# Attention, output projection and routed FFN on 8 cores: split chunk loads and a longer lead of the statistics pass

**Profile.** One profiled execution on the slowest core, in us unless ns is written; L12 is line 12 of the kernel. 1 busy time (PEld: TensorE's weight loads), 2 busy tenths in 40 slices (PEclk: granted clock), 3 DMA queues, 4 the chain that ended last, 5 costly groups with the idle time before them and its releaser, 6 DMA issues.

```text
span 4267.0 us, 52005 instructions; the slowest of 8 cores (4245.2 to 4267.0 us)
## 1 busy us (share of the span) xinstructions
PE 3836.0 (90%) x15185; PEld 1364.1 (32%) x15488; DVE 2268.9 (53%) x4060; ACT 1393.1 (33%) x1578; POOL 187.8 (4%) x303
## 2 busy tenths in 40 slices
PE   6999999999789999999999999999999999875653
PEld 2444444444312222222222222222222222332221
DVE  0000000000078888787888888887888873136554
ACT  1111111111114444444444444444444444012111
POOL 0000000000000000000000000000000000000000
PEclk9999999999859898898988889898998889987776
DMA  9444944495110110011000001000010103232002
GB/s 140 71 68 79 163 74 79 79 147 90 59 30 1 26 26 11 16 26 25 1 26 25 16 11 26 25 3 24 26 25 1 26 5 55 40 59 40 1 40 119
DMA packets 196284, 192.35 MB, mean 45 GB/s; under 512 B 79154, under 2 KB 187826, under 8 KB 192434
## 3 DMA queue, kind: packets, MB, share of 16 engines
q0 software_dynamic: 95408, 88.20, 15.8%
q1 hardware_dynamic: 100610, 100.81, 7.8%
HBM read 218.30 MB, written 58.72 MB: 65 GB/s over the span
## 4 chain that ended last, share of the span: by engine, by line
PE 80%; DVE 7%; issue 6%; DMA 4%; ACT 2%; DVEq 0%; ACTq 0%; POOL 0%; POOLq 0%; SPq 0%
PE psB L524 10%; PE psF L346 10%; PE psA L497 6%; PE psA L490 6%; PE psC L497 6%; PE psC L490 6%; PE psB L199 5%; PE psF L199 5%; PE psC L199 5%; PE psD L671 5%; DVE pa L357 4%; PE psC L229 4%; PE psF L229 3%; PE psB L229 3%; PE psE L843 2%
## 5 line engine op out<-in xcount | busy, mean ns | idle before, releaser
L357 DVE TENSOR_REDUCE pa<-psF 128x1 f32<-128x512 f32 x2048 | 1317.9, 685 | 1513.8 <-PE psF L346 1485.6
L346 PE MATMUL psF<-AB 128*128 128x512 bf16 x2002 | 717.1, 430 | 61.3 <-DVE pa L357 33.8
L474 ACT ACTIVATE AB<-psA 128x1024 bf16<-128x1024 f32 x512 | 524.4, 1024 | 713.6 <-PE psA L497 679.1
L474 ACT ACTIVATE AB<-psC 128x1024 bf16<-128x1024 f32 x512 | 524.4, 1024 | 618.9 <-PE psC L497 583.9
L524 PE MATMUL psB<-AB 128*128 128x512 bf16 x1996 | 613.8, 408 | 4.0 <-DVE pa L357 1.1
L422 DVE TENSOR_TENSOR acc<-acc,AB 128x1024 bf16<-128x1024 bf16 x768 | 526.0, 685 | 34.8 <-ACT AB L474 28.4
L490 PE MATMUL psA<-X,onesmb 1*128 1x512 bf16 x1024 | 341.6, 416 | 33.4 <-ACT obuf L447 30.7
L490 PE MATMUL psC<-X,onesmb 1*128 1x512 bf16 x1024 | 341.1, 415 | 30.3 <-ACT obuf L447 27.9
L346 PEld LDWEIGHTS psF<-AB 128*128 128x128 bf16 x2048 | 217.0, 106 | 446.6 <-issue 293.6
L497 PE MATMUL psA<-AB 128*128 128x512 bf16 x990 | 337.7, 424 | 6.3 <-issue 4.5
L497 PE MATMUL psC<-AB 128*128 128x512 bf16 x992 | 337.1, 422 | 6.1 <-issue 3.8
(11 more groups left out here) (81 smaller groups left out, 2045.1 us busy)
## 6 DMA issues: line engine op xcount, KB each, us to landing
C<-xTb POOLq DMA_DIRECT2D x20, 2048.0 KB, 25.0
kdram<-B SPq DMA_DIRECT2D x8, 2048.0 KB, 10.8
vdram<-B SPq DMA_DIRECT2D x32, 512.0 KB, 2.8
AB<-kdram SPq DMA_DIRECT2D x32, 512.0 KB, 3.8
AB<-vdram SPq DMA_DIRECT2D x32, 512.0 KB, 4.3
y<-obuf SPq DMA_DIRECT2D x16, 1024.0 KB, 3.9
AB<-wkT POOLq DMA_DIRECT2D x4, 2048.0 KB, 31.2
AB<-wvT POOLq DMA_DIRECT2D x4, 2048.0 KB, 31.7
```

What stands on the lines that cost most here:

```text
L346: r.op("tensor", lambda eng, ga=ga, qh=qh, par=par, j=j, c=c: eng.matmul(psF[:, (ga % 2) * 512:(ga % 2 + 1) * 512], qbuf(par)[:, qh * 1024 ...
L357: r.op("vector", lambda eng, ga=ga, scc=scc: eng.reduce_max(pa[:, scc:scc + 1], psF[:, (ga % 2) * 512:(ga % 2 + 1) * 512], axis=AX.X), [(S ...
L474: r.op("scalar", lambda eng, gk=gk, slot=slot: eng.activation(ring(gk), slot[:, :], AF.Exp), [(S_["exp"], 1)])
```

**Timings so far.**

| what | value |
|---|---|
| time, median of 2 runs | 4577.59 us (4562.15 to 4593.03) |
| the profiled execution's own time | 4268.54 us |
| span of the profiled core | 4267.0 us |
| PE (TensorE matmul) busy | 3836.0 us, 90% |
| DVE (VectorE) busy | 2268.9 us, 53% |
| ACT (ScalarE) busy | 1393.1 us, 33% |
| mean granted TensorE clock, cores | 0.891 to 0.895 |
| attention, in the profiled execution | about 1169 to 3600 us |
| output projection | about 3600 to 3867 us |

**Reference program.**

```python
# x: (4, 4096, 2048) float32, 16 heads of 128
xq, xk, xv = x @ wq.T, x @ wk.T, x @ wv.T            # split into heads
scores = einsum('bqhd,bkhd->bhqk', xq, xk)           # not scaled
out = einsum('bhqk,bkhd->bqhd', softmax(scores), xv) # heads joined again
x = layernorm(x + out @ wo.T)
# 8 experts of rank 64, the one with the largest router probability
h = einsum('nd,erd->ner', x, A)
y = einsum('ner,eor->neo', h, B) / 64
x = layernorm(x + y[chosen expert] * its probability)
```

**Modification.** Each load of a chunk into a buffer C during the output projection becomes four loads of a quarter each, with a semaphore for each buffer and quarter. The matmuls of the first query tile wait for the quarter of the weights that they read, and the adds wait for a quarter of the residual at every fourth query tile. Apart from that, pass A runs 100 groups ahead instead of 96, and the transfers of its maxima are issued two positions earlier.

```diff
--- before.py
+++ after.py
@@ -126,7 +126,8 @@
     semnames = ("wA wAf x0 x1 xf0 xf1 mmP1 evP1 sp kv0 kv1 kvg0 kvg1 sc exp avf "
                 "bc nrm c0 c1 c2 op r1 st1 sq1 vch sch n1 tx "
                 "asc ard stq xrg xr csd dnb rcp lnr xg0 xg1 xg2 xg3 xg4 xg5 xg6 xg7 "
-                "txev txes wF h lg co mk yy x2 n2 out ld0 ld0g").split()
+                + "".join(f"c{s}p{p} " for s in range(3) for p in range(4))
+                + "txev txes wF h lg co mk yy x2 n2 out ld0 ld0g").split()
     S_ = {n: Sem(e(nc.semaphore(f"s_{n}")), n) for n in semnames}
 
     r = Rec()
@@ -531,7 +532,7 @@
     emit_loads(0)
     emit_loads(1)
     r.wait("tensor", S_["ld0"], lds0)
-    for ga in range(96):
+    for ga in range(100):
         emit_passA_mm(ga)
         emit_passA_dve(ga)
         if ga == 63:
@@ -548,17 +549,17 @@
             if p == 64 * (hh - 1):
                 emit_loads(hh)
         for j in range(4, 8):
-            if p == 4 * (j - 4) + 4:
+            if p == max(0, 4 * (j - 4) + 2):
                 emit_stat_dma(1, j)
         for vhg in range(2, NVH):
             for j in range(8):
-                if p == 32 * (vhg - 2) + 20 + 4 * j:
+                if p == 32 * (vhg - 2) + 18 + 4 * j:
                     emit_stat_dma(vhg, j)
 
         if kt == 4 and vh >= 1:
             emit_den(vh - 1)
         emit_scoresB(vh, kt)
-        ga0 = 2 * (p + 48)
+        ga0 = 2 * (p + 50)
         if ga0 + 1 < 2048:
             emit_passA_mm(ga0)
             emit_passA_mm(ga0 + 1)
@@ -608,6 +609,7 @@
         knd, g = item
         return (S_["op"], 16 * (g + 1)) if knd == "wo" else (S_["r1"], 16 * (g + 1))
 
+    c_piece = {}
     for i, (knd, g) in enumerate(slot_items):
         slot = i % 3
         if slot_uses[slot] == 0:
@@ -616,16 +618,15 @@
             sem, v = item_consumed(slot_items[i - 3])
             r.wait("gpsimd", sem, v)
         src = woT if knd == "wo" else xnat
-        r.op("gpsimd", lambda eng, slot=slot, g=g, src=src: eng.dma_start(
-            C_[slot][:, :], dap(src, g * 512, [[D, 128], [128 * D, 16], [1, 512]])),
-            [(S_["c" + str(slot)], 16)])
+        for pc in range(4):
+            ps = S_[f"c{slot}p{pc}"]
+            r.op("gpsimd", lambda eng, slot=slot, g=g, src=src, pc=pc: eng.dma_start(
+                C_[slot][:, pc * 2048:(pc + 1) * 2048],
+                dap(src, g * 512 + pc * 4 * 128 * D,
+                    [[D, 128], [128 * D, 4], [1, 512]])),
+                [(ps, 16)])
+            c_piece[((knd, g), pc)] = (ps, ps.n)
         slot_uses[slot] += 1
-    c_counts = {}
-    cnt = [0, 0, 0]
-    for i, item in enumerate(slot_items):
-        slot = i % 3
-        cnt[slot] += 16
-        c_counts[item] = cnt[slot]
 
     def ln_finalize(r_s1, r_s2, r_a, r_b, lo=0, n=16):
         def rng(base):
@@ -661,11 +662,12 @@
     for g in range(4):
         swo = slot_of[("wo", g)]
         sxr = slot_of[("xr", g)]
-        r.wait("tensor", S_["c" + str(swo)], c_counts[("wo", g)])
         for qt in range(16):
             half = opidx % 2
             r.wait("tensor", S_["r1"], opidx - 1)
             for dc in range(16):
+                if qt == 0 and dc % 4 == 0:
+                    r.wait("tensor", *c_piece[(("wo", g), dc // 4)])
                 incs = [(S_["op"], 1)] if dc == 15 else []
                 r.op("tensor", lambda eng, g=g, qt=qt, dc=dc, half=half, swo=swo:
                      eng.matmul(psD[:, half * 512:(half + 1) * 512],
@@ -673,8 +675,8 @@
                                 C_[swo][:, dc * 512:(dc + 1) * 512],
                                 start=(dc == 0), stop=(dc == 15)), incs)
             r.wait("vector", S_["op"], opidx + 1)
-            if qt == 0:
-                r.wait("vector", S_["c" + str(sxr)], c_counts[("xr", g)])
+            if qt % 4 == 0:
+                r.wait("vector", *c_piece[(("xr", g), qt // 4)])
             r.op("vector", lambda eng, g=g, qt=qt, half=half, sxr=sxr:
                  eng.tensor_add(A_[qt][:, g * 512:(g + 1) * 512],
                                 psD[:, half * 512:(half + 1) * 512],
```

**Effect.** New time over old: 0.9957, so close to no change.

The changed kernel takes 4258.07 us (median of 19 runs, 4242.28 to 4765.67). The kernel before, timed again beside it, takes 4481.99 us (median of 18, 4267.96 to 4651.84). So measured the ratio is 0.9957, with a 95% interval of 0.9942 to 0.9971, and the kernel before takes 4268 to 4275 us. The change gains 0.43%, about 18 us. The first two executions of the kernel before, 4562 and 4593 us, whose median of 4577.6 us the prediction started from, lie 7% above that.

A forecast was written before the change was run, and what follows sets the result against it. The output projection was taken as bound by the tensor engine, except for stalls at column groups 1 to 3 awaiting the residual. Saving 33 us, less 1.4 us for the lead, gave -32 us from 4577.6: 4546 us, range 4500 to 4585.

The forecast's parts named there:

- The starting time: Whole kernel: the sum was subtracted from the timed 4577.6 us, 7% longer than the profiled execution, without scaling for that.
- The quarters: Output projection, starts of column groups 1 to 3: first add after about 7.4 us, about 1 us left each, 33 us saved.
- the quarters of the weights: Output projection: splitting the weight chunks gives nothing, since no wait of the tensor engine there is put down to them.
- The lead: Pass A: four more groups before the first position cost 3.1 us, the last positions give back 1.7 us; net about +1.4 us.
- The strongest way to slower: Projection loads: quarters served side by side or each paying 2.8 us; stalls stay and grow 25 us, about 4604 us.

**Why the prediction missed.**

The forecast was 32 us less, 4546 us, in a range of 4500 to 4585 us. Measured were 18 us less (ratio 0.9957) and 4258 us. Two terms of the sum failed: the time that it started from, and the price of running pass A (the pass that computes the row maxima ahead of time) 100 groups ahead instead of 96. The main cause of the small gain is the second: the quartered loads took 35.4 us off the slowest core, and the longer lead gave 14.1 us back.

**The starting time was wrong.** The forecast subtracted from 4577.6 us, the median of two executions, though the profiled execution of the same kernel had taken 4268.5 us. The two were 7% longer, and the kernel before, timed beside the changed one, took 4268 to 4275 us in the executions that the ratio of 0.9957 is formed from. The profiled execution was the one to start from. This alone put the time outside the range.

**The quarters were right, their sum in part by luck.** The forecast was that the whole 2 MB chunk of the residual is what VectorE's adds wait for, that its first quarter would be there after 7.4 us and the later ones ahead of their adds, and that 33 us would come free. The first quarter landed after 7.75 us on the slowest core, the adds still waited only three times, the projection went from 260.1 to 225.1 us in the mean of the cores, and with the quarters alone the mean core took 4227.5 us instead of 4260.9, 33.4 less (from 24 cores). But the 33 us were meant as waits of TensorE, taken from the slowest core, the worst of the eight. In the mean of the cores TensorE's waits for the adds fell by 28.7 us, from 30.4 to 1.7. The other 6.3 us of the projection's 35.0 go with a term that the forecast did not have: the granted clock over the projection was 0.92 to 0.94 before, with three stalls, and 0.99 after, without them. That the quarters of the weights give nothing follows from the trace of before, in which TensorE never waited for them; they were not run apart.

**The lead was mis-sized.** The forecast had 3.1 us for four more groups ahead, less 1.7 us at the end, so 1.4 us net. With the longer lead alone, and whole chunks, the mean core took 10.9 us more (4271.8 instead of 4260.9 us) and the slowest 14.3 us more (4288.2 instead of 4273.9 us), at a ratio of 1.0044 (1.0028 to 1.0060). On top of the quarters it cost 8.0 and 14.1 us (4235.5 instead of 4227.5, and 4252.6 instead of 4238.5 us; the figures of the quarters alone come from few executions, 24 cores and two slowest cores). The forecast treated the attention as a sum of full TensorE time in which groups can be moved, and took the clock for the same in both kernels. What the profiles show in its place:

- The granted clock at the end of the attention. After the pause at the change to the last half head TensorE is at 1.2 GHz. With the attention in its old order it was back at 2.4 GHz after about 14 or 31 us, on each of 16 profiled cores. In the changed kernel it stayed at 1.2 GHz on two cores of eight until the attention was over, 80 us on, and from the end of pass A to the projection they needed 124.5 us where another core needed 93.9 for the same instructions. From the start of pass A to the projection these two took 2455 and 2458 us, and the other six 2430.0 us in the mean, just as the cores of the kernel before (2430.1). So in this profile the whole cost of the lead lies in that stretch. A core that is late by 30 us hardly moves the mean, but eight cores race and the slowest counts. With 96 groups ahead and whole chunks the spans have a standard deviation of 9.7 us, in the changed kernel 12.3, with the lead alone 13.9.
- More waiting inside the attention, which did not lengthen it here. Moved by two positions, pass A let TensorE stand idle 91 to 97 us instead of 84 to 86 between 1240 and 3490 us with the lead alone, waiting for maxima of VectorE and for exponentials of ScalarE. In the changed kernel it was 96 to 102 us, and yet the six cores without the long stretch took no longer over the attention than before. With 104 groups ahead the idle time was back at 87 us and the kernel slower still.

What sets off the long stretch is shown only in part. It isn't the number of groups ahead (92 had it on three cores of eight, 104 on five), nor where pass A ends (with the old end restored two cores of eight still had it), nor the quarters (alone, none of eight). What stays is that the changed moment at which TensorE pauses decides it; this is argued, not shown. And the profile of the lead alone had no such core, though its mean core was 9.0 us longer than in the profile of the kernel before. That part of the cost is spread over all stages, 3.4 us at most in one, and its cause stays open.

The Trainium skill, page "TensorE: Matmul & The Clock Gate", section "What's actually happening", says that the low clock is the default and that activity releases it. The trace agrees for most cores. It doesn't for the late ones: from 3560 to 3590 us TensorE was busy for all of 30.00 us and the clock stayed at 0.50. The Trainium skill, same page, section "Seeing it yourself", warns that the records of the clock can be unreliable, tells of a clock stuck low for 50 us and more, and advises a cross-check. Here the matmuls confirm the records: 67 in 30 us at the low clock against 100 in 25 us.

**The strongest way to slower did not happen.** It was that the quarters are served side by side or pay their fixed cost in turn, for 25 us more. The adds' wait for transfers fell from 51.2 to 22.3 us on the slowest cores.

**What to carry to other kernels.**

A stall at a stage's start which the chain of waits lays on one large transfer can be priced well: the first piece's landing time against the work already buffered. Splitting the load gave 33 us of the 33 forecast, though 6 us of the projection's gain go with the clock, which no longer fell at the stalls. A move of work within a stream that is tight on several engines cannot be priced by adding up its instructions: run the parts of such a change apart, and here only the quarters would have been kept. When the time is that of the slowest of many cores, look at the spread of their spans and the granted clock by stage, and start from executions whose time agrees with the profile.

**What was not expected of the hardware.**

- TensorE can stay at 1.2 GHz for 80 us while it is busy without a gap, and on other cores of the same execution come back after 14 us, on the same instructions. In the changed kernel it cost 30 us on each of two cores. With the old end of pass A restored, the two profiled cores that had it were the two late ones, at 4252 and 4254 us against 4222 to 4238 us.
- A small VectorE operation right behind the operation whose result it reads costs more in waiting (0.17 us) than it lasts (0.16 us). With the 256 of them issued two positions later (100 groups ahead, whole chunks), the pass A stage fell by 47 us, from 2338.4 to 2291.3 us in the mean of the profiled cores, and the mean core took 35.7 us less than in the kernel before, as much as the quarters gave. How much of this comes from the wait that is gone, and how much from where the operation now stands in the half head, was not run apart. VectorE is no idle bystander there: it is busy for 83% of the time from 1240 to 3490 us, against 53% of the whole span.
